# Attention scores as three fp32r products of split K and Q in a fused attention and FFN layer

## The edit

After the rope sum, K and Q are split: a copy into `roped_hi` rounds to fp32r (`rope_hi`, ScalarE for both), and `rope_lo` subtracts it from the unsplit value (GpSimd for K, VectorE for Q). Each score product becomes three fp32r products into the same bank: high by high, high by low, low by high. `roped` now has one buffer, the two split tiles have two. The lists of steps contain the new steps, and the other steps stand in another order in all five lists. The lists are cut here to the first lines of two of them; the rest of the diff is whole.

```diff
 DVE_STEPS = in_order("""
...
-    summed.Q2@0 summed.V1@0 summed.Q3@0 summed.V2@0 summed.V3@0 sine.Q@0 summed.K1@1 summed.K2@1 rope_sum.Q@0
-    summed.K3@1 masked.0@0 masked.1@0 summed.Q1@1 summed.Q2@1 recip.0@0 summed.Q3@1 masked.2@0 summed.V1@1 summed.V2@1
+    summed.Q2@0 summed.V1@0 summed.Q3@0 summed.V2@0 summed.V3@0 summed.K1@1 summed.K2@1 summed.K3@1 sine.Q@0
+    rope_sum.Q@0 summed.Q1@1 summed.Q2@1 summed.Q3@1 rope_lo.Q@0 weigh.0@0 summed.V1@1 masked.0@0 summed.V2@1
...
 PE_STEPS = in_order("""
...
-    project.K0@1 project.K1@1 project.K2@1 turn_v@0 project.K3@1 project.Q0@1 scores.0@0 scores.1@0 project.Q1@1
+    project.K0@1 project.K1@1 project.K2@1 turn_v@0 project.K3@1 project.Q0@1 project.Q1@1 own@0 project.Q2@1
+    project.Q3@1 project.V0@1 project.V1@1 project.V2@1 scores.0@0 scores.1@0 project.V3@1 scores.2@0 project.K0@2
...
@@ -243,7 +247,9 @@
             part = early("part", [P, SUM_BUFS, S])
             acc = early("acc", [P, 3, S])
             swapped = early("swapped", [P, 2, S])
-            roped = early("roped", [P, 2, 2, S])
+            roped = early("roped", [P, 2, S])
+            roped_hi = early("roped_hi", [P, 2, 2, S], F32R)
+            roped_lo = early("roped_lo", [P, 2, 2, S], F32R)
             o_weights = early("o_weights", [P, 2, HPG, HID])
             o_scales = early("o_scales_sb", [P, 2, O_COLS])
             own = early("own", [OWN, HID])
@@ -297,6 +303,7 @@
             sem("pj_done"), sem("pj_scaled"), sem("pj_summed"), [sem(f"{n}_summed") for n in "kqv"])
         swap_done = {Q: sem("q_swapped"), K: sem("k_swapped")}
         cos_set, sin_set, rope_set = ([sem(f"{n}_{what}") for n in "kq"] for what in ("cosine", "sine", "roped"))
+        roped_hi_set, roped_lo_set = ([sem(f"{n}_roped_{x}") for n in "kq"] for x in ("hi", "lo"))
         s_done, s_masked, p_exp, p_recip, p_normed, p_turned, v_turned, pt_copied = (
             sem("s_done"), sem("s_masked"), sem("p_exp"), sem("p_recip"), [sem(f"p_normed{n}") for n in range(TT)],
             sem("p_turned"), sem("v_turned"), sem("pt_copied"))
@@ -451,8 +458,8 @@
             eng.wait_ge(rope_in, 32)
             eng.wait_ge(acc_set[w], g + 1)
 
-            after(eng, s_done, TT * (g - 1))
-            src, dst = acc[:, w], roped[:, g % 2, w]
+            after(eng, roped_lo_set[w], g)
+            src, dst = acc[:, w], roped[:, w]
             if w == Q:
                 src, dst, table = all_heads(src), all_heads(dst), rope_of_q(0)
             else:
@@ -463,8 +470,21 @@
         def rope_sum(eng, ops, g, w):
             eng.wait_ge(cos_set[w], g + 1)
             eng.wait_ge(sin_set[w], g + 1)
-            dst = roped[:, g % 2, w]
+            dst = roped[:, w]
             ops.tensor_tensor(dst, dst, swapped[:, w], ALU.add).then_inc(rope_set[w], 1)
+
+        def roped_high(eng, ops, g, w):
+            eng.wait_ge(rope_set[w], g + 1)
+
+            after(eng, s_done, TT * (g - 1))
+            src, dst = roped[:, w], roped_hi[:, g % 2, w]
+            last = ops.activation(dst, src, ACT.Copy) if ops is nc.scalar else ops.tensor_copy(dst, src)
+            last.then_inc(roped_hi_set[w], 1)
+
+        def roped_low(eng, ops, g, w):
+            eng.wait_ge(roped_hi_set[w], g + 1)
+            ops.tensor_tensor(roped_lo[:, g % 2, w], roped[:, w], roped_hi[:, g % 2, w],
+                              ALU.subtract).then_inc(roped_lo_set[w], 1)
 
 
         def split_hi(eng, ops, u):
@@ -494,6 +514,10 @@
                 cosine(eng, ops, g, WHICH[at])
             if name == "rope_sum":
                 rope_sum(eng, ops, g, WHICH[at])
+            if name == "rope_hi":
+                roped_high(eng, ops, g, WHICH[at])
+            if name == "rope_lo":
+                roped_low(eng, ops, g, WHICH[at])
             if name == "split_hi":
                 split_hi(eng, ops, int(at))
             if name == "split_lo":
@@ -901,11 +925,15 @@
             def scores(g, n):
                 nn = TT * g + n
                 if n == 0:
-                    pe.wait_ge(rope_set[K], g + 1)
-                    pe.wait_ge(rope_set[Q], g + 1)
+                    pe.wait_ge(roped_lo_set[K], g + 1)
+                    pe.wait_ge(roped_lo_set[Q], g + 1)
                 after(pe, s_masked, nn - 1)
-                nc.tensor.matmul(s_bank[nn % 2][:, 0:seen(n)], roped[:, g % 2, Q, n * P:(n + 1) * P],
-                                 roped[:, g % 2, K, 0:seen(n)], start=True, stop=True).then_inc(s_done, 1)
+                to, at = s_bank[nn % 2][:, 0:seen(n)], slice(n * P, (n + 1) * P)
+                q_hi, q_lo = roped_hi[:, g % 2, Q, at], roped_lo[:, g % 2, Q, at]
+                k_hi, k_lo = roped_hi[:, g % 2, K, 0:seen(n)], roped_lo[:, g % 2, K, 0:seen(n)]
+                nc.tensor.matmul(to, q_hi, k_hi, start=True, stop=False)
+                nc.tensor.matmul(to, q_hi, k_lo, start=False, stop=False)
+                nc.tensor.matmul(to, q_lo, k_hi, start=False, stop=True).then_inc(s_done, 1)
 
             def turn(g, n):
                 pe.wait_ge(p_normed[n], g + 1)
```

More of the change, by code:

```diff
@@ L91 @@
 SP_STEPS = in_order("""
[L92 to L96, removed]
@@ L97 @@
-POOL_STEPS = in_order("""
[L98 to L106, removed]
@@ L107 @@
-ACT_STEPS = in_order("""
[L108 to L122, removed]
@@ L123 @@
-DVE_STEPS = in_order("""
-    look.0@0 moment.0@0 variance.0@0 look.1@0 inverse.0@0 moment.1@0 center_x.0@0 look.2@0 variance.1@0 look.3@0
-    moment.2@0 inverse.1@0 moment.3@0 variance.2@0 variance.3@0 center_x.1@0 inverse.2@0 inverse.3@0 x_lo.0@0
-    center_x.3@0 x_lo.1@0 scale_up.q@0 scale_up.kv@0 x_lo.2@0 x_lo.3@0 summed.K1@0 summed.K2@0 summed.K3@0 summed.Q1@0
-    summed.Q2@0 summed.V1@0 summed.Q3@0 summed.V2@0 summed.V3@0 sine.Q@0 summed.K1@1 summed.K2@1 rope_sum.Q@0
-    summed.K3@1 masked.0@0 masked.1@0 summed.Q1@1 summed.Q2@1 recip.0@0 summed.Q3@1 masked.2@0 summed.V1@1 summed.V2@1
[L129 to L147, removed]
@@ new lines @@
+    load_x.0@0 load_x.1@0 load_x.2@0 load_x.3@0 load.K@0 load_small.scales@0 load.Q@0 load.K@1 load.K@2 load.V@0
+    load_small.rope_k@0 load_small.rope_q@0 load.V@1 load.Q@1 load_small.own@0 load.K@3 load.O@0 load_small.mask@0
+    load.V@2 load.Q@2 load.K@4 load.Q@3 load.V@3 load.O@1 load.V@4 load.Q@4 load.V@5 load.K@5 load_ffn@4 load.Q@5
+    load.V@6 load.K@6 load.O@2 load.K@7 load.Q@6 load_ffn@1 load.Q@7 load.O@3 load.O@4 load.V@7 load_ffn@2 load.O@5
+    load.O@6 load.O@7 load_ffn@3""")
@@ new lines @@
+POOL_STEPS = in_order("""
+    center_x.2@0 convert.K@0 convert.Q@0 convert.V@0 convert.K@1 sine.K@0 cosine.K@0 convert.K@2 rope_sum.K@0
+    convert.Q@1 cosine.Q@0 rope_lo.K@0 cosine.K@1 convert.K@3 cosine.Q@1 sine.K@1 normed.0@0 convert.Q@2 normed.1@0
+    rope_sum.K@1 normed.2@0 convert.K@4 rope_lo.K@1 convert.Q@3 cosine.Q@2 normed.3@0 sine.K@2 cosine.K@2 normed.1@1
+    rope_sum.K@2 normed.0@1 rope_lo.K@2 cosine.K@3 sine.K@3 normed.2@1 rope_sum.K@3 normed.3@1 cosine.Q@3 rope_lo.K@3
+    normed.0@2 convert.Q@4 convert.K@5 normed.1@2 normed.2@2 convert.K@6 cosine.K@4 convert.Q@5 normed.3@2 cosine.Q@4
+    convert.Q@6 sine.K@4 normed.0@3 normed.1@3 normed.2@3 rope_sum.K@4 rope_lo.K@4 cosine.K@5 sine.K@5 normed.3@3
+    cosine.Q@5 rope_sum.K@5 normed.0@4 rope_lo.K@5 normed.1@4 normed.2@4 normed.3@4 convert.K@7 cosine.K@6 sine.K@6
+    convert.Q@7 rope_sum.K@6 normed.0@5 cosine.Q@6 normed.1@5 normed.2@5 rope_lo.K@6 normed.3@5 cosine.K@7 normed.0@6
+    normed.1@6 sine.K@7 rope_sum.K@7 cosine.Q@7 normed.2@6 rope_lo.K@7 normed.3@6 normed.0@7 normed.1@7 normed.2@7
+    normed.3@7""")
@@ new lines @@
+ACT_STEPS = in_order("""
+    root_x.0@0 root_x.1@0 x_hi.0@0 root_x.2@0 x_hi.1@0 root_x.3@0 x_hi.2@0 x_hi.3@0 scaled.K0@0 scaled.Q0@0 swap.K@0
+    scaled.V0@0 convert.V@1 scaled.K0@1 swap.Q@0 scaled.Q0@1 rope_hi.K@0 rope_hi.Q@0 scaled.V0@1 swap.K@1 swap.Q@1
+    exp.0@0 copy_v@0 scaled.K0@2 exp.1@0 rope_hi.Q@1 copy_pt.0@0 convert.V@2 exp.2@0 scaled.Q0@2 rope_hi.K@1
+    copy_pt.1@0 copy_pt.2@0 exp.3@0 scaled.V0@2 exp.0@1 exp.1@1 swap.K@2 scaled.K0@3 swap.Q@2 copy_pt.3@0 convert.V@3
+    convert.V@4 exp.2@1 scaled.Q0@3 rope_hi.K@2 copy_o.1@0 rope_hi.Q@2 copy_v@1 swap.K@3 copy_pt.0@1 exp.3@1
+    copy_pt.1@1 scaled.V0@3 copy_pt.2@1 exp.0@2 exp.1@2 rope_hi.K@3 swap.Q@3 scaled.K0@4 copy_pt.3@1 exp.2@2
+    rope_hi.Q@3 scaled.Q0@4 copy_v@2 copy_pt.0@2 convert.V@5 exp.3@2 copy_o.1@1 copy_pt.1@2 copy_pt.2@2 scaled.V0@4
+    exp.0@3 exp.1@3 swap.Q@4 swap.K@4 scaled.K0@5 exp.2@3 copy_pt.3@2 exp.3@3 scaled.Q0@5 rope_hi.K@4 copy_v@3
+    copy_pt.0@3 rope_hi.Q@4 copy_pt.1@3 swap.K@5 copy_pt.2@3 copy_o.1@2 scaled.V0@5 swap.Q@5 exp.0@4 exp.1@4
+    copy_pt.3@3 scaled.K0@6 rope_hi.K@5 exp.2@4 rope_hi.Q@5 convert.V@6 copy_o.1@3 copy_v@4 copy_pt.0@4 exp.3@4
+    scaled.Q0@6 copy_pt.1@4 copy_pt.2@4 swap.K@6 scaled.V0@6 copy_pt.3@4 exp.0@5 exp.1@5 swap.Q@6 rope_hi.K@6 exp.2@5
+    scaled.K0@7 copy_v@5 copy_pt.0@5 rope_hi.Q@6 convert.V@7 exp.3@5 copy_o.1@4 copy_pt.1@5 scaled.Q0@7 copy_pt.2@5
```

(72 more changed lines are left out.)

## The computation

```python
q = hidden_states @ _dequant(q_codes, q_scales)   # k, v alike
q = _rope(q)
k = _rope(k)
scores = jnp.einsum('bhqd,bhkd->bhqk', q, k) * scale + mask[None, None]
attn = jax.nn.softmax(scores, axis=-1)
out = jnp.einsum('bhqk,bhkd->bhqd', attn, v)
...
return out @ _dequant(o_codes, o_scales)
...
x = x + attention(_layernorm(x))
x = x + ffn(_layernorm(x))   # rms norm, silu(gate) * up, down
```

## The kernel as it stood

| | before |
|---|---|
| time, median of 3 runs | 191.22 us (188.84 to 191.91) |
| the profiled execution | 189.23 us, its slowest core's span 187.4 us (all cores 183.5 to 187.4) |
| TensorE busy | 171.6 us (92% of the span) |
| VectorE busy | 149.6 us (80%) |
| ScalarE busy | 104.7 us (56%) |
| GpSimd busy | 88.7 us (47%) |
| the eight groups' last output product ends at | about 144.7 us |

### Profiler output for the unedited kernel

How to read it: one execution, slowest core, us unless ns; L and a number is a source line. 1 busy time by engine, 2 the same in 40 slices (tenths; PEclk the granted TensorE clock), 3 DMA queues, 4 the chain that set the end, 5 groups by cost and what they waited for, 6 DMA issues and landing times. The chain is left out here.

```text
span 187.4 us, 3076 instructions; the slowest of 8 cores (183.5 to 187.4 us)
## 1 busy us (share of the span) xinstructions
PE 171.6 (92%) x928; PEld 110.4 (59%) x928; DVE 149.6 (80%) x349; ACT 104.7 (56%) x234; POOL 88.7 (47%) x89
## 2 busy tenths in 40 slices
PE   6865586799989999999999999999999999999993
PEld 6754152276366566576466556555665547888881
DVE  1866998897999998897899988679629947888951
ACT  3244449678666883939977738363570551532600
POOL 2037997758679586785999458721310000000000
PEclk9999999999999999999999999999999998888888
DMA  5999969999992997999699896493999997000001
GB/s 171 215 304 332 315 171 295 287 274 324 355 323 72 280 315 257 299 308 311 219 315 261 295 264 191 143 247 94 302 276 317 367 343 267 2 0 0 2 0 56
DMA packets 8512, 42.96 MB, mean 229 GB/s; under 512 B 944, under 2 KB 1328, under 8 KB 4528
## 3 DMA queue, kind: packets, MB, share of 16 engines
q1 hardware_dynamic: 8496, 42.77, 74.1%
HBM read 42.50 MB, written 0.26 MB: 228 GB/s over the span
## 5 line engine op out<-in xcount | busy, mean ns | idle before, releaser
L446 POOL TENSOR_SCALAR probs<-probs,recips 128x128 f32<-128x128 f32 (+3 forms) x32 | 23.3, 731 | 26.9 <-DVE recips L740 25.7
L946 PE MATMUL bank<-o_weights,o_sb 128*128 128x512 f32 x64 | 31.6, 600 | 0.0
L898 PE MATMUL bank<-xt_hi,codes 128*128 128x512 f16 x60 | 22.9, 381 | 5.8 <-DVE part L719 2.1
L723 DVE SCALAR_TENSOR_TENSOR part<-bank,scales_sb,part 128x512 f32<-128x512 f32 x32 | 23.9, 746 | 4.4 <-ACT part L595 1.2
L748 DVE SCALAR_TENSOR_TENSOR o_weights<-codes_in,o_scales_sb 128x512 f32<-128x512 int32 x32 | 22.7, 729 | 3.8 <-DMA o_scales_sb<-o_scales 3.8
L624 ACT ACTIVATE swapped<-acc 64x512 f32<-64x512 f32 x32 | 20.1, 629 | 6.4 <-DVE acc L719 5.7
L403 POOL TENSOR_SCALAR codes<-codes_in 128x512 f16<-128x512 int32 (+1 forms) x17 | 21.4, 1257 | 4.5 <-DMA codes_in<-qkv_codes 3.2
L898 PE MATMUL bank<-xt_lo,codes 128*128 128x512 f16 x60 | 22.7, 379 | 0.0
L907 PE MATMUL bank<-roped 128*128 128x128 f32 (+3 forms) x64 | 22.3, 440 | 0.0
L602 ACT ACTIVATE probs<-probs,lowest 128x128 f32<-128x128 f32 (+3 forms) x32 | 17.8, 558 | 7.0 <-DVE lowest L733 6.9
L894 PE MATMUL bank<-xt_hi,codes 128*128 128x128 f16 x128 | 17.3, 219 | 3.6 <-POOL codes L403 2.9
(11 more groups left out here) (99 smaller groups left out, 351.1 us busy)
## 6 DMA issues: line engine op xcount, KB each, us to landing
codes_in<-qkv_codes SPq DMA_DIRECT2D x8, 1024.0 KB, 11.0
codes_in<-o_codes SPq DMA_DIRECT2D x8, 1024.0 KB, 7.2
o_scales_sb<-o_scales SPq DMA_DIRECT2D x8, 1024.0 KB, 10.2
codes_in<-qkv_codes SPq DMA_DIRECT2D x16, 256.0 KB, 10.2
codes_in<-down_w SPq DMA_DIRECT2D x1, 3584.0 KB, 18.0
gate<-gate_w SPq DMA_DIRECT2D x3, 1024.0 KB, 13.3
up<-up_w SPq DMA_DIRECT2D x3, 1024.0 KB, 15.3
up<-x SPq DMA_DIRECT2D x4, 256.0 KB, 3.7
```

The source lines that it names most:

```text
L446: last = ops.tensor_scalar(p, p, by, 1.0, ALU.mult, ALU.mult)
L723: last = nc.vector.scalar_tensor_tensor(out=dst, in0=src[:], scalar=by, in1=so_far, op0=ALU.mult, op1=ALU.add)
L898: last = nc.tensor.matmul(dst[:], wk[:, kb], xx[:, kb], start=xx is xt_hi, stop=xx is xt_lo)
L946: nc.tensor.matmul(y_bank[:], o_sb[:, g % 2, n * OWN:(n + 1) * OWN], o_weights[:, g % 2, n], start=False, stop=nn == NH - 1).then_inc(out_ ...
```

## Measured

Slower: a run takes 4.7% more time than it did.

| | before | after |
|---|---|---|
| time, median of 4 runs | 190.86 us (188.84 to 191.91) | 198.76 us (198.11 to 200.50) |
| ratio after to before, 95% interval | | 1.0468 (1.0334 to 1.0602) |
| the profiled execution | 189.23 us, span 187.4 us | 198.11 us, span 196.3 us |
| TensorE, VectorE busy | 171.6, 149.6 us | 171.0, 159.5 us |
| ScalarE, GpSimd busy | 104.7, 88.7 us | 113.1, 100.4 us |

The change makes the kernel 4.7% slower. In some executions the cores of one die have a lower granted clock and take longer; ratios, and times called undisturbed, leave these out.

The account below looks back on a forecast made before the run. TensorE was taken as the bound where the change acts: of its 3.7 us gain about 1 us is lost to VectorE's added work, so 191.2 - 2.7 = 188.5 us, range 184.5 to 193.0.

Parts of the forecast that it names:

- TensorE bounds the kernel where the change acts: Attention, 95 to 110 us: TensorE busy all 15.00 us, VectorE 13.98 us, so the change takes time from TensorE.
- The scores are emitted later for it: Step lists: K and Q reach the scores some 2 us later, so score products are placed later; no cost given.
- only about 1 us of TensorE's gain is lost: Front of each group (sums, rope, mask) slows on VectorE, losing about 1 us of TensorE's 3.7 us.
- The saving per score tile: Score products on TensorE: three fp32r replace one fp32, saving 0.39 to 0.55 us a group, 3.1 to 4.4 over eight.
- the 0.213 got by scaling with the mean clock of a window: One 512-column fp32r product on TensorE: 0.263 us at granted clock 0.81, so about 0.213 us at full clock.
- the 0.1 that was allowed for: Score tiles of 128 columns: between a gain of 0.06 us and a loss of 0.1 us.
- The added work: Splits of K and Q: 9.9 us of copies on ScalarE, subtractions of 10.7 us on GpSimd and 6.1 us on VectorE.
- The first two fit into idle time: ScalarE's copies (9.9 us) and GpSimd's subtraction (10.7 us) fit into those engines' idle time.
- The named danger: VectorE becomes the bound, its 6.1 us lands on the end, 2 us hidden: 195 us; slower by over 2%, 0.15.
- Nothing to change behind the attention: After the attention, the rest of the kernel was expected to stay unchanged.

## Review

### Why the prediction was wrong

The main cause: the order of the steps that came with the change. The kernel before, given the five new lists and no split at all, took 199.2 us in its one undisturbed execution, where before took 188.6 us in that session; with group 0's scores moved forward it took 198.6 us, 1.046 times the time of before (1.036 to 1.056). The full change took 198.8 us, 1.047 times (1.033 to 1.060). Within these intervals, some 1% either way, the splits cost nothing in the new order, and the new order costs all of it. Most of the loss is TensorE standing idle between 20 and 95 us: 6.0 us before, 13.4 us with the new order alone, 13.7 us with the change.

- **TensorE bounds the kernel where the change acts, so what it saves comes off the end.** This was read from one stretch, 95 to 110 us, where TensorE was busy for 15.00 of 15.00 us, and it still is there after the change. The loss lies earlier: from 20 to 95 us TensorE is idle for 13.7 us instead of 6.0. Of these 7.7 us, 6.1 are longer waits for VectorE to sum the projections out of their banks (10.9 us instead of 4.8; 11.0 with the new order and no split). One full stretch was taken for the whole attention.
- **"The scores are emitted later for it", and only about 1 us of TensorE's gain is lost.** This is the step that failed: the new order was put at no cost. The prediction saw that the scores had moved back in the lists and took it as the cure for a longer path, free of charge. It was not: without any split the same order took 199.2 us, 10.6 us more than before. All five lists were new, and the prediction priced the operations and not the lists.
- **The saving per score tile, 3.1 to 4.4 us in all.** Too large, though the sign is right. One fp32r product of 512 columns took 0.23 us and not the 0.213 got by scaling with the mean clock of a window, and the time did not fall in proportion to the columns. Three took 0.70 us at 512 columns, 0.53 at 384, about 0.40 at 256 and 0.36 at 128, 1.99 us a group; the fp32 products took 0.86, 0.64, 0.43 and 0.22, 2.15 us. That saves 0.16 us a group, about 1.3 us over eight. The narrow tiles took the gain back: at 128 columns the loss is 0.14 us, somewhat more than the 0.1 that was allowed for.
- **The added work: 9.9 us on ScalarE, 10.7 on GpSimd, 6.1 on VectorE.** The sizes are right (10.1, 11.1 and 6.1 us). "The first two fit into idle time" holds in the new order, where the time with splits is the time without. It does not hold in the old one: with the copies and subtractions put into the old lists by hand, and nothing waiting for them, the kernel took 203.3 and 206.2 us, against 189.6 us without them, though each engine had the idle time in sum. With the scores made of them it took 211.5 us.
- **The named danger, VectorE as the bound with 195 us.** The side was right and the mechanism was not. VectorE's subtraction is not the loss, since the order without it is as slow, and VectorE itself is busy for less of the stretch from 20 to 95 us (66.2 us instead of 67.8). TensorE does wait for sums on VectorE, but VectorE is not full there: it has 8.9 us of idle time of its own.
- **"Nothing to change behind the attention."** Nearly so. From the FFN's first product to the end, the eight cores took 36.3 to 37.6 us after the change, and six of those of before 36.1 to 36.3 us. The other two of before, the core shown among them, had a granted clock of 0.84 from 160 us on and took 39.7 us; that is why the FFN of the core shown starts 11.35 us later and its last step on VectorE only 7.99 us later.
- **What the prediction did not have: the clock falls where TensorE idles.** The mean granted clock of the two cores over the whole span is the same (0.965 and 0.969), but it lies elsewhere. From 35 to 50 us it was 1.00 on all eight cores before and 0.81 to 0.89 after. The same products ahead of the FFN kept TensorE busy for 134.9 to 136.9 us before, and for 137.2 to 139.7 us with the new order and no split (the four cores of its undisturbed die). So some 2 to 3 us of the loss are longer products and not idle time; no run kept the clock up in the new order to measure this by itself.

What stays open: which steps of the new lists lose the time. It is not the first loads (put back to their old places in the changed kernel, 198.7 us), and not the place of the first scores (put back in the new order without splits, 198.6 us). The lists depend on each other so strongly that halves of the two orders can't be compared: the changed kernel with the old list of loads took 218.8 us, with TensorE waiting 14.8 us for a single load, and the kernel before with the new list of loads alone took 200.0 us, with GpSimd waiting 16.3 us for codes. Whether an order exists in which the splits gain their 1.3 us was not tried.

### What to carry to other kernels

When engines run fixed lists and wait for each other in both directions, a changed order is a change of its own, and has to be priced like one: run the new order without the new operations first. Idle time summed over an engine's span is no room for new work unless the work's input is there when the list comes to it; an engine that waits at one step holds back all that follows. And look for the bound in each stretch, not in the fullest one.
